# Layer 0 attention: where the product with V stands among scores and maxima

## What was changed

The product with V moves to four places in three steps: behind the first maxima where the step's number is a multiple of three, directly behind the first scores in the next step, and in the third step as two halves of its 256 columns each, the first ahead of the step's first scores, the second behind its second scores. ScalarE reads `ps_v` behind the second exponent where a unit's last product is halved.

```diff
+    WHOLE, FRONT, BACK = slice(0, QC), slice(0, QC // 2), slice(QC // 2, QC)
+    VALUES_AT = ({"tops 0": WHOLE}, {"scores 0": WHOLE}, {"begin": FRONT, "scores 1": BACK})
...
-                def values(s):
+                def values(s, columns=slice(0, QC)):
...
-                    pe.wait_ge(exp_done, 2 * s + 2)
-                    if s == 0:
-                        pe.wait_ge(v_done, NT)
-                    elif s == first:
-                        pe.wait_ge(raw_ready, u)
+                    if columns.start == 0:
+                        pe.wait_ge(exp_done, 2 * s + 2)
+                        if s == 0:
+                            pe.wait_ge(v_done, NT)
+                        elif s == first:
+                            pe.wait_ge(raw_ready, u)
                     for h in range(GROUP):
                         d = (g * GROUP + h) * D
-                        mm = pe.matmul(ps_v[h * D:(h + 1) * D, :], v_sb[:, kt, d:d + D], prob[s % NP][:, h, :],
-                                       start=(s == first), stop=(s == last), skip_group_check=True)
-                    if not plan.pe_sums(s):
+                        mm = pe.matmul(ps_v[h * D:(h + 1) * D, columns], v_sb[:, kt, d:d + D], prob[s % NP][:, h, columns],
+                                       start=(s == first and columns.start == 0), stop=(s == last), skip_group_check=True)
+                    if columns.stop == QC and not plan.pe_sums(s):
                         mm.then_inc(pv_done, 1)
...
+                def values_behind(s, place):
+
+
+                    columns = VALUES_AT[s % 3].get(place)
+                    if s >= LAG and columns:
+                        values(s - LAG, columns)
+
                 for s in range(NS):
+                    values_behind(s, "begin")
                     scores(s, 0)
+                    values_behind(s, "scores 0")
                     for n in plan.tops_after[s, 0]:
                         top_product(n)
-                    if s >= LAG:
-                        values(s - LAG)
+                    values_behind(s, "tops 0")
                     scores(s, 1)
+                    values_behind(s, "scores 1")
                     for n in plan.tops_after[s, 1]:
                         top_product(n)
...
+                def take_values_at(s, halved):
+                    for u in range(NU - 1):
+                        if s == plan.span[u][1] + LAG and ("begin" in VALUES_AT[s % 3]) == halved:
+                            take_values(u)
+
                 for s in range(NS):
                     exponents(s, 0)
-                    for u in range(NU - 1):
-                        if s == plan.span[u][1] + LAG:
-                            take_values(u)
+                    take_values_at(s, halved=False)
                     exponents(s, 1)
+                    take_values_at(s, halved=True)
```

## The program it belongs to

```python
q = proj(Wq, bq); k = proj(Wk, bk); v = proj(Wv, bv)
q = q * cos + rotate_half(q) * sin
k = k * cos + rotate_half(k) * sin
scores = jnp.einsum('bhqd,bhkd->bhqk', q, k) * scale
probs = jax.nn.softmax(scores, axis=-1)
ctx = jnp.einsum('bhqk,bhkd->bhqd', probs, v)
```

## Baseline

| what | before |
|---|---|
| time, median of 3 runs | 2762.95 us (2760.46 to 2765.03) |
| profiled execution: own time, span | 2758.39 us, 2756.7 us |
| TensorE busy, 200 to 1000 us | 778.68 us of 800 |
| GpSimd busy, same stretch | 690.62 us of 800 |
| VectorE busy, same stretch | 559.51 us of 800 |
| ScalarE busy, same stretch | 437.84 us of 800 |
| granted TensorE clock, same stretch | 1.00 |

### One profiled run, no edit

The page is one execution under the profiler, slowest core; times in us unless marked ns, Lnnn a source line. Parts: engine busy times, 40 slices in busy tenths (PEclk is TensorE's granted clock), DMA queues, the critical chain, the costliest instruction groups (busy, mean ns, idle before and its releaser), DMA issues. The chain is left out here.

```text
span 2756.7 us, 42246 instructions
## 1 busy us (share of the span) xinstructions
PE 2448.6 (89%) x16082; PEld 1256.9 (46%) x16082; DVE 1743.5 (63%) x2574; ACT 1189.1 (43%) x1549; POOL 1644.7 (60%) x711
## 2 busy tenths in 40 slices
PE   8899999999999999867599999999595788888888
PEld 3344444444444444325477777777352222222244
DVE  5777767766677677139554444444366878776567
ACT  1105555555555555624133333333221465665633
POOL 1006999988899989841155665656126277875333
PEclk9999999999999999989799999999797899999999
DMA  6513435334444343553499999999621000000032
GB/s 222 188 55 84 101 81 127 81 87 94 112 109 99 81 96 66 115 159 118 130 251 245 252 241 251 248 246 242 192 98 39 28 9 5 9 5 13 14 111 85
DMA packets 160680, 330.08 MB, mean 120 GB/s; under 512 B 19728, under 2 KB 72592, under 8 KB 151056
## 3 DMA queue, kind: packets, MB, share of 16 engines
q0 software_dynamic: 39696, 145.77, 24.8%
q1 hardware_dynamic: 120832, 182.17, 20.4%
HBM read 180.30 MB, written 79.17 MB: 94 GB/s over the span
## 5 line engine op out<-in xcount | busy, mean ns | idle before, releaser
L677 DVE TENSOR_REDUCE at_top<-at_pair 128x2 f32<-128x1024 f32 x512 | 622.1, 1220 | 270.3 <-PE at_pair L511 270.1
L369 POOL TENSOR_TENSOR at_acc<-at_acc,at_prob 128x2048 f32<-128x2048 f32 x155 | 720.3, 4647 | 100.8 <-DMA at_prob<-at_prob 75.1
L615 ACT ACTIVATE at_prob<-at_pair 128x1024 f32<-128x1024 f32 x512 | 522.9, 1025 | 490.8 <-PE at_pair L533 470.8
L533 PE MATMUL at_pair<-at_q,at_k 64*128 64x512 f32 x2048 | 417.9, 488 | 0.0
L1007 DVE TENSOR_REDUCE at_top<-at_pair 128x2 f32<-128x1024 f32 (+3 forms) x320 | 330.5, 1059 | 110.9 <-PE at_pair L897 57.2
L983 ACT ACTIVATE at_prob<-at_pair 128x1024 f32<-128x1024 f32 (+3 forms) x320 | 280.5, 895 | 218.1 <-PE at_pair L884 118.2
L511 PE MATMUL at_pair<-at_k,at_q 64*128 64x512 f32 x2048 | 342.0, 415 | 12.6 <-issue 9.0
L1541 PE MATMUL ex_ps_g<-ex_xeT,ex_gu 128*128 128x256 f32 x1536 | 343.5, 380 | 0.0
L1511 POOL DMA_INDIRECT mid_x2sum<-ex_y,ex_to x128 | 206.4, 1613 | 209.1 <-issue 167.5
L1541 PEld LDWEIGHTS ex_ps_g<-ex_xeT,ex_gu 128*128 128x128 f32 x1536 | 288.1, 191 | 36.8
L547 PE MATMUL at_ps_v<-at_prob,v 128*32 128x512 f32 x2048 | 274.3, 608 | 2.5 <-ACT at_both L621 2.5
(11 more groups left out here) (238 smaller groups left out, 3189.3 us busy)
## 6 DMA issues: line engine op xcount, KB each, us to landing
at_prob<-at_prob POOLq DMA_DIRECT2D x65, 1024.0 KB, 7.4
ex_gu<-in_gate_up SPq DMA_DIRECT2D x64, 768.0 KB, 6.3
mid_qk<-at_k SPq DMA_DIRECT2D x64, 256.0 KB
ex_dn<-in_down SPq DMA_DIRECT2D x64, 256.0 KB, 4.4
at_k<-mid_qk SPq DMA_DIRECT2D x8, 1024.0 KB, 8.1
at_q<-mid_qk SPq DMA_DIRECT2D x32, 256.0 KB, 6.3
at_q<-mid_qk SPq DMA_DIRECT2D x128, 64.0 KB, 5.6
mid_ctx<-at_ctx SPq DMA_DIRECT2D x32, 256.0 KB, 2.3
```

What stands on the lines that cost most here:

```text
L369: pool.tensor_tensor(acc[u % 2][:], acc[u % 2][:], prob[s % NP][:], ALU.add).then_inc(pool_done, 1)
L533: mm = pe.matmul(to[:, r, :], k[g % 2][p][at, kt * P:(kt + 1) * P], q[u % 3][p][o][at, :], start=False, stop=(o == 1))
L615: act.activation(prob[s % NP][:, 2 * p:2 * p + 2, :], bank("score", 2 * s + p)[:], ACT.Exp, scale=D ** -0.5).then_inc(exp_done, 1)
L677: dve.reduce_max(top[u % 2][:, 2 * p:2 * p + 2, j, part], bank("top", n)[:], AX).then_inc(top_done, 1)
```

## A guess before measuring

TensorE's fixed order was taken to bound layer 0, its one regular loss being the maxima's wait for the previous step's exponent. 44 - 20 - 8 - 2 = 14 us gained gave 2749 us, range 2730 to 2770 us.

## On the chip

New time over old: 1.0021, so close to no change.

The changed kernel takes 2769.24 us (median of 11 runs, 2762.15 to 2773.23) against 2762.95 us before, a ratio of 1.0021 with a 95% interval from 1.0011 to 1.0031: slightly slower, where a gain of 14 us was forecast. The profiled execution took 2772.78 us, so it stands near the upper end of the runs; the one before took 2758.39 us.

What follows compares the result with a forecast made beforehand.

Steps and rivals of the forecast that it cites:

- The wait of the maxima for the exponent would go from some 200 steps: Layer 0, maxima after a step's first scores: no more waiting for the previous step's exponent, 200 x 0.22 = 44 us gained.
- A net gain of 14 us from the steady steps: Whole forecast for layer 0's steps: 44 us of removed waits less 20, 8 and 2 us of costs.
- 44 - 20 - 8 = 16 us: 44 us from removed waits, less 20 us for halved products, less 8 us for weight loads of maxima behind products.
- A product of 256 columns costs 0.57 us: Half product with V on TensorE: 0.57 us to the next start, against 1.00 us for a whole one.
- The two prices that the prediction estimated without a row: On TensorE: 0.1 us for entering the product with V once more, 0.05 us for unhidden weight loads of maxima behind it.
- Nothing else in the program moves: Outside the listed gain and costs in layer 0, the rest of the program keeps its time, giving 2749 us.
- every turnaround of the ring: Ring tile's turnaround of three items: sometimes without a product with V before; after the change each holds a whole or half.
- 2 us for VectorE and GpSimd: Deduction for VectorE's reciprocals between maxima in half-product turnarounds and for GpSimd holding probability buffers more often: 2 us for both.
- The way to slower that was named: Weight loads behind products cost 0.2 us each, short turnarounds wait for VectorE: 55 us against 44, 2774 us; slower given 0.20.

## Afterwards

### Why the prediction was wrong

**The main cause.** A gain of 14 us was forecast and the kernel became 6.3 us slower (2769.24 against 2762.95 us). The gain came: a plain step takes 3.55 us where it took 3.64, or some 20 us over 14 of the 16 units (a unit has 16 steps). All of it was lost again once a unit, mostly at the turn. There TensorE transposes the maxima of the following unit, VectorE negates them, and scores wait for the negation. VectorE's order puts the negation behind the next maxima, so that from TensorE's product for these maxima to the scores some 2.5 us pass, in the old order as in the new ones. In the kernel before, the product with V stood in this gap and left a wait of 0.83 us. The new pattern has three steps and a unit 16, so that in 10 of 14 units the product stands ahead of the maxima, and the wait is 1.82 us. The two steps around the turn take 10.7 us more over the 14 units, steps in which reciprocals of VectorE hold up the maxima 6.9 us, the steps at the closing product of the denominators 2.2 us: 19.8 us, the whole gain. Behind six of the ten long waits TensorE's granted clock fell to half for a few us, 1.55 us lost each; these 9.3 us made it a loss, in the profiled execution, which took 11.2 us more from the first turn to the last. Moving the product away from the gap in the kernel before, once a unit, with nothing else changed, cost 12.5 us (2777.40 against 2764.86 us, ratio 1.0045 [1.0030, 1.0059]).

**The wait of the maxima for the exponent would go from some 200 steps: right.** The idle time of their weight loads on the exponent fell from 79.7 to 5.0 us.

**A net gain of 14 us from the steady steps: right in size.** It is some 20 us over 14 units, against 44 - 20 - 8 = 16 us over all 16 in the sum. A product of 256 columns costs 0.57 us, as forecast. The two prices that the prediction estimated without a row came out near: entering the product with V takes 0.09 us more (0.78 us from the start of scores ahead of it, 0.69 ahead of maxima; 0.1 was estimated), and maxima directly behind it reach the next scores in 0.58 us instead of 0.47, 0.11 us more where 0.05 was estimated. The Trainium skill, "TensorE: Matmul & The Clock Gate", Part 3, "The mechanism", says that a weight load overlaps running matmuls only where its row group differs; by that rule maxima behind a product that uses all 128 rows should show their load. The trace agrees: behind the product with V the first load of the maxima starts with their first matmul, behind scores 0.23 us ahead of it.

**"Nothing else in the program moves": the step that failed.** The sum treated 256 steps alike and put the turn at nothing. Its wait of 0.83 us stood in the trace before, once a unit, right behind a product with V that the change moves; the prediction did not ask what that product was hiding. It counted that a product stands in every turnaround of the ring afterwards; at the turn this does not help, since the product has to stand behind the maxima that VectorE takes ahead of the negation. The runs showed 10.7 us more at the turn, and 9.3 us of half clock behind it, where the sum had none.

**2 us for VectorE and GpSimd: too small.** TensorE's waits for the maxima are 7.5 us in the changed kernel (4.4 + 1.8 + 1.3 for scores, maxima and turns); the 15 waits of scores, 0.29 us each, set the scores back by 0.46 us each. With the pattern fixed within the unit, so that the product stands in the gap at every turn, the waits for the negation were 11.6 us again and no half clock was left, but the waits for the maxima grew to 13.4 us, because reciprocals of 0.94 us fell between the maxima of short turnarounds; that kernel took 2769.54 us, no better. Waits for GpSimd differ by 1.2 us between the traces (6.7 and 5.5). With GpSimd's additions made over half of the columns in both kernels (the sums of the others left out) the change still costs 9 us (2758.24 against 2749.19).

**The way to slower that was named** (weight loads at 0.2 us, waits for VectorE, 55 us of price, 2774 us) came near in time by another way: the loads cost 0.11 us, and waits for VectorE in short turnarounds some 7 us. That 2769.24 us lies inside the stated range of 2730 to 2770 us, at its end, is owed to the width of the range.

**GpSimd is what comes next.** Fixed within the unit in another phase, the pattern keeps the product in the gap and most reciprocals out of the short turnarounds. A unit without disturbance then takes 59.67 us, against 60.70 before, but the kernel took 2785.25 us, because GpSimd does not keep up with that pace (12 of 14 intervals were 60.3 us or longer). With GpSimd's additions over half of the columns the same order took 2743.71 us. So the order is worth 12 us (835.0 us from first to last turn, against 847.1 for the old order with such additions) only where GpSimd has room.

**Open.** The turn was tested by itself, for one of the two worse kinds of unit; what the reciprocals and the closing product cost is read from the trace alone. Why the clock fell behind some long waits and not behind others is not known. The share of the half clock in the median is not shown: the profiled execution is 14.4 us over its counterpart before, the medians differ by 6.3, and only one execution is traced.

### What to carry to other kernels

Before moving filler work, list the rare waits too, and see which of them the moved work was standing in front of: here one wait a unit, with what followed it, returned what the 16 steps of the unit gained. A pattern whose period does not divide the unit's meets every special step in every phase; price each of them. And where a second engine runs at almost the same unit length, freeing the first gains little, and can lose, as here with GpSimd.

### What was not expected of the hardware

Waits of 1.82 us on TensorE were followed by a granted clock of 0.50 in six of ten cases, about 1.55 us lost each. With GpSimd's additions over half of the columns it was again six of ten, in part at other units; in the old order with the product moved at the turn, two of 14. Behind the 14 waits of 0.83 us of the kernel before the clock stayed at 1.00. The Trainium skill, "TensorE: Matmul & The Clock Gate", "HAM oscillation — how this bites in real kernels", describes a kernel in which each wait for a DMA between groups of matmuls lets the clock fall, so that the next group starts slow. The trace agrees in kind, as all these spells stand behind waits, but here eight of 24 such waits had one (six of ten and two of 14).

Speeding up TensorE by 1 us a unit made the kernel 20 us slower (2785.25 against 2765.34 us before beside it), and with half of each of GpSimd's additions left out it was 22 us faster than before (2743.71 us). GpSimd's idle time on its accumulating DMAs rose from 69.4 to 98.8 us, and their median time to land from 7.4 to 8.0 us; which of them leads is not shown.
